# A four-layer graph network on one core: symmetrising the adjacency matrix inside the first product instead of ahead of it

### What is the reference?

```python
h = relu(layernorm(x))                       # over the 128 features
A_norm = relu((A + A.T) * 0.5)
D = A_norm.sum(axis=1)
d = where(D > 0, D ** -0.5, 0)
L = eye(N) - d[:, None] * A_norm * d[None, :]
x = x + relu(L @ (h @ W))                    # layer 0
# layer 1: h = relu(layernorm(x)); attention of h masked by adj == 0
# layer 3 needs: deg = (A+I).sum(0) + (A+I).sum(1) - diag(A+I)
```

### What does the change do?

`prepare` is replaced by `degrees`, which leaves only numbers per node in SBUF, and `product(..., "L0", ...)` by `laplacian`, which does the first product in the transposed form of `spread` and symmetrises each piece of the matrix as it arrives. The host now also lays out: `up` (of each row tile the columns from the diagonal block on, side by side), `lo` (the same of the transposed matrix), `rows` and `adjT` (the matrix and its transpose as 4 x 16 contiguous pieces of 128 x 512) and `x` as contiguous tiles. `h0` and `anorm` are no longer written or read. A second `retire` follows `degrees`. The mask in DRAM and in `attention` changes its order, so that the row of one j is contiguous (`mT[:, j]` in place of `mT[:, :, j]`, L1285). The core of the diff, with the removed functions left out:

```diff
+UPPER = [sum(T - k for k in range(t)) * P for t in range(T + 1)]
+def degrees(prog, io, keep, up_d, lo_d, x_tiles, a_col, wc_t):
+    XR = 3; GROUPS = 4; GT = T // GROUPS; GW = GT * B
...
+        def _(sp):
+            for t in range(T):
+                sp.dma_start(up[:, cut(t)], up_d[:, cut(t)]).then_inc(a_in[t], 16)
+                sp.dma_start(lo[:, cut(t)], lo_d[:, cut(t)]).then_inc(a_in[t], 16)
+                if t >= XR:
+                    sp.wait_ge(stats_own, t - XR + 1)
+                sp.dma_start(xt[:, t % XR], x_tiles[t]).then_inc(x_in[t % XR], 16)
...
+        def _(pool):
+            for g in range(GROUPS):
+                pool.wait_ge(measured, g + 1)
+                pool.tensor_tensor(scale[:, g * GW:(g + 1) * GW], var[:, g * GW:(g + 1) * GW],
+                                   half[:, g * GW:(g + 1) * GW], ALU.pow).then_inc(powered, 1)
+            pool.wait_ge(own, 4)
+            pool.tensor_tensor(keep["dinv"][:, :], small[:, 1], keep["halves"][:, :], ALU.pow).then_inc(powered, 1)
...
+        def _(act):
+            for t in range(T):
+                act.wait_ge(added, t + 1)
+                act.activation(lo[:, cut(t)], up[:, cut(t)], ACT.Relu,
+                               accum_out=sym[:, t:t + 1]).then_inc(relued, 1)
...
+        def _(dve):
+            for t in range(T):
+                dve.wait_ge(a_in[t], 32)
+                dve.tensor_tensor(diag[:, t], up[:, UPPER[t]:UPPER[t] + P], ident[:, :], ALU.mult).then_inc(dia_own, 1)
+                dve.wait_ge(dia_own, t + 1)
+                dve.tensor_tensor(up[:, cut(t)], up[:, cut(t)], lo[:, cut(t)], ALU.add).then_inc(added, 1)
+                dve.wait_ge(x_in[t % XR], 16 * (t // XR + 1))
+                for b in range(B):
+                    last = dve.bn_stats(six[:, t * B + b], xt[:, t % XR, b])
+                last.then_inc(stats_own, 1)
+                if t % GT == GT - 1:      # every fourth tile: 32 bn_aggr, two small ops, measured
...
+            dve.tensor_reduce(keep["dia"][:, :], diag[:, :, :], AX.X, ALU.add).then_inc(own, 1)
+            dve.wait_ge(relued, T)
+            dve.wait_ge(columned, 1)      # then five small ops on 16 columns, gscale and gshift
...
+        def _(pe):
+            for t in range(T - 1):
+                pe.wait_ge(relued, t + 1)
+                for u in range(t + 1, T):
+                    at = UPPER[t] + (u - t) * P
+                    last = pe.matmul(pc[:, u:u + 1], lo[:, at:at + P], ones[:, 0:1], ...)
...
+def laplacian(prog, io, keep, x_tiles, w_d):
+    R = 3; PIECES = CH * T
+    FINISH, ADD, NORMALISE, SCORE = 1, (2, 5, 8, 11), (3, 6, 9, 12), (4, 7, 10, 13)
...
+        def _(sp):
+            def piece(gp):
+                if gp >= R:
+                    sp.wait_ge(a_low, gp - R + 1)
+                    sp.wait_ge(masked, gp - R + 1)
+                    sp.wait_ge(totalled, gp - R + 1)
+                for k, name in enumerate(("rows", "pieces")):
+                    sp.dma_start(raw[:, gp % R, k], io[name][gp // T, gp % T]).then_inc(raw_in[gp % R], 16)
+            for gp in range(PIECES):
+                piece(gp)
+                if gp < T:
+                    features(gp)          # x tile, after g_low of tile gp - 2
+                if gp:
+                    store_mask(gp - 1)    # 64 KB to mT
...
+        def _(act):
+            def total(gp):
+                act.wait_ge(raw_in[gp % R], 32 * (gp // R + 1))
+                for k in range(2):
+                    last = act.activation(raw[:, gp % R, k], raw[:, gp % R, k], ACT.Copy,
+                                          accum_out=parts[:, k, gp % T, gp // T:gp // T + 1])
+                last.then_inc(totalled, 1)
+            def high(gp):                 # after used(gp - 3), summed_a(gp), and fixed on the diagonal
+                act.activation(a_hi[:, gp % R], raw[:, gp % R, 0], ACT.Copy if diagonal(gp) else ACT.Relu)
+            def features(s):              # 8 activations 128x128 with scale and bias: g_hi
+            def finish(c):                # 4 copies of acc to ut, then 8 relus of the projected banks to y
+            def normalise(t):             # ln.scalar (8 activations), stores of x1 and h1
+            total(0)
+            total(1)
+            for gp in range(PIECES):
+                if gp < T:
+                    features(gp)
+                total(gp + 2)
+                high(gp)
+                if gp >= T and gp % T == FINISH:
+                    finish(gp // T - 1)
+                if gp >= T and gp % T in NORMALISE:
+                    normalise(gp // T * CH - CH + NORMALISE.index(gp % T))
+            finish(CH - 1)
+            for j in range(CH):
+                normalise(T - CH + j)
...
+        def _(dve):
+            def add(gp):                  # mask (tensor_scalar to uint8), then rows + columns;
+                                          # on a diagonal piece also max(0) and - 2 deg on the diagonal block
+            def low(gp):
+                dve.wait_ge(a_high, gp + 1)
+                dve.scalar_tensor_tensor(a_lo[:, gp % R], raw[:, gp % R, 0], 0.0, hi, ALU.max,
+                                         ALU.subtract).then_inc(a_low, 1)
+            def features(s):              # 8 tensor_scalar 128x128, then g_lo in one 128x1024
+            def join(t):                  # y + x, statistics; POOL then raises to -0.5
+            def score(t):                 # two products and two sums of 128x1024
+            add(0)
+            for gp in range(PIECES):
+                if gp < T:
+                    features(gp)
+                add(gp + 1)
+                low(gp)                   # then finish, join or score where gp % T says so
+            finish(CH - 1)                # then five small ops: deg3
+            for j in range(CH):
+                join(T - CH + j)
+            for j in range(CH):
+                score(T - CH + j)
...
+        def _(pe):                        # as spread: 24 matmuls a piece, 32 projecting ones a chunk
...
-                                             cols[:, b.par, 0, j:j + 1], mT[:, :, j],
+                                             cols[:, b.par, 0, j:j + 1],
+                                             mT[:, j].rearrange("p (c i) -> p c i", i=P),
...
-        prepare(prog, io, keep, x, adj, wa, wcT)
-        product(prog, io, keep, "l0", io["anorm"], io["h0"], dict(w=w0), "L0",
-                x.rearrange("b (t p) f -> t p b f", p=P))
+        degrees(prog, io, keep, up, lo, x, wa, wcT)
+        prog.retire()
+        laplacian(prog, io, keep, x, w0)
```

More of the change, by code:

```diff
@@ L22 @@
 SPREAD = 40.0
+CH = 4
+CW = N // CH
+RING = 4
 class Tile:
@@ L525, in _ @@
         @block.scalar
         def _(act):
-            def split(t):
-                if t.within(2, T):
-                    act.wait_ge(multiplied, t.n - 1)
-                act.wait_ge(a_in, t.n * 16 + 16)
-                act.activation(a_hi[:, t.par], a_raw[:, :, :], ACT.Copy).then_inc(a_high, 1)
-            split(Tile(0))
-            for s in range(T):
-                act.wait_ge(g_in[s % 4], 16 * (s // 4 + 1))
-                sc = 1.0 if scale is None else scale[:, s:s + 1]
-                act.activation(g_hi[:, s], ring[s % 4][:, :, :].rearrange("p b f -> p (b f)"), ACT.Copy,
-                               scale=sc).then_inc(g_high, 1)
@@ new lines, in _ @@
+            dve.wait_ge(own, 3)
+            dve.scalar_tensor_tensor(safe, total, 0.5, flag, ALU.mult, ALU.add).then_inc(own, 1)
+            dve.wait_ge(own, 4)
+            dve.tensor_scalar(keep["ndeg2"][:, :], safe, -2.0, None, ALU.mult)
+            dve.wait_ge(powered, GROUPS)
+            dve.tensor_tensor(mean[:, :], mean[:, :], scale[:, :], ALU.mult).then_inc(own, 1)
+            dve.wait_ge(powered, GROUPS + 1)
+            dve.wait_ge(own, 5)
+            wide = over(keep["dinv"][:, :], B)
@@ L662, in _ @@
+            split = lambda a: a.rearrange("p (t b) -> p t b", b=B)
+            dve.tensor_tensor(keep["gscale"][:, :, :], split(scale[:, :]), wide, ALU.mult)
+            dve.tensor_tensor(keep["gshift"][:, :, :], split(mean[:, :]), wide, ALU.mult)
+            dve.tensor_scalar(keep["nhd"][:, :], keep["dinv"][:, :], -0.5, None, ALU.mult)
         @block.tensor
         def _(pe):
[L664 to L681 removed]
@@ new lines, in _ @@
+            for k in range(2):
+                pe.matmul(pw[:, k], wide_a[:, k], wct[:, :], start=True, stop=True).then_inc(wa_summed, 1)
+            for t in range(T - 1):
+                pe.wait_ge(relued, t + 1)
+                for u in range(t + 1, T):
+                    at = UPPER[t] + (u - t) * P
+                    last = pe.matmul(pc[:, u:u + 1], lo[:, at:at + P], ones[:, 0:1], start=(t == 0 and u == 1),
+                                     stop=(t == u - 1), skip_group_check=True)
@@ L2264, with pieces, upper @@
     node = _np.argsort(column)
-    lay = {
-        "x": a["x"][:, node],
-        "adj": a["adj"][node][:, node],
```

(12 more changed lines are left out.)

796 lines of the change are left out of this document (315 added, 481 removed).

### Where does the old version spend its time?

One profiled execution on the slowest core, in us unless ns is written; L12 is line 12 of the kernel. 1 busy time (PEld: TensorE's weight loads), 2 busy tenths in 40 slices (PEclk: granted clock), 3 DMA queues, 4 the chain that ended last, 5 costly groups with the idle time before them and its releaser, 6 DMA issues. The chain is left out here.

```text
span 3260.9 us, 39367 instructions
## 1 busy us (share of the span) xinstructions
PE 2769.7 (85%) x14579; PEld 2328.9 (71%) x14579; DVE 1667.9 (51%) x3028; ACT 1309.5 (40%) x2329; POOL 222.8 (7%) x121
## 2 busy tenths in 40 slices
PE   1327999939998996799999999698989895999987
PEld 1215888839998996688887877586868684787753
DVE  3884455446667664322232122488787874422346
ACT  3763222234566553211121111366767674211235
POOL 0230111100110001000000000001010100000000
PEclk9758999969999997899999999899999997999999
DMA  6555343341223312522232221301121125412248
GB/s 265 197 197 206 117 147 122 111 137 40 65 68 93 100 40 66 177 71 71 97 133 69 64 71 65 129 14 39 27 78 26 52 52 161 141 53 87 91 163 303
DMA packets 251407, 342.71 MB, mean 105 GB/s; under 512 B 11856, under 2 KB 177008, under 8 KB 240496
## 3 DMA queue, kind: packets, MB, share of 16 engines
q1 hardware_dynamic: 248944, 336.41, 31.1%
q10 hardware_dynamic: 2304, 4.20, 0.4%
HBM read 218.78 MB, written 121.78 MB: 104 GB/s over the span
## 5 line engine op out<-in xcount | busy, mean ns | idle before, releaser
L985 PE MATMUL l_acc<-l_a_hi,l_g_hi 128*128 128x512 f32 x1536 | 602.3, 392 | 48.4 <-DVE l_g_lo L916 39.3
L985 PE MATMUL l_acc<-l_a_lo,l_g_hi 128*128 128x512 f32 x1536 | 599.2, 390 | 0.0
L985 PE MATMUL l_acc<-l_a_hi,l_g_lo 128*128 128x512 f32 x1536 | 598.9, 390 | 0.0
L908 DVE TENSOR_TENSOR l_a_lo<-l_raw,l_a_hi 128x512 fp32r<-128x512 f32 x192 | 132.7, 691 | 771.0 <-ACT l_a_hi L858 771.0
L1341 PE MATMUL n_acc<-n_hb,n_p 128*128 128x129 f32 x4096 | 484.5, 281 | 47.2 <-DVE n_u L1299 30.9
L1341 PEld LDWEIGHTS n_acc<-n_hb,n_p 128*128 128x128 f32 x4096 | 478.3, 197 | 48.8 <-issue 28.3
L858 ACT ACTIVATE l_a_hi<-l_raw 128x512 fp32r<-128x512 f32 x192 | 121.2, 631 | 853.8 <-PE l_acc L985 817.9
L985 PEld LDWEIGHTS l_acc<-l_a_hi,l_g_hi 128*128 128x128 f32 x1536 | 289.4, 188 | 110.3 <-DVE l_g_lo L916 39.6
L1921 ACT ACTIVATE r_gate<-r_ps,r_bias 128x512 f32<-128x512 f32 (+2 forms) x504 | 297.6, 639 | 109.4 <-PE r_ps L2062 77.8
L1283 DVE SCALAR_TENSOR_TENSOR n_p<-n_e,n_cols,c_mT 128x2048 f32<-128x2048 f32 x128 | 295.9, 2345 | 81.7 <-ACT n_e L1253 60.9
L985 PEld LDWEIGHTS l_acc<-l_a_lo,l_g_hi 128*128 128x128 f32 x1536 | 289.3, 188 | 61.3 <-issue 1.4
(11 more groups left out here) (220 smaller groups left out, 3946.6 us busy)
## 6 DMA issues: line engine op xcount, KB each, us to landing
l_raw<-in_adjT_dram SPq DMA_DIRECT2D x192, 256.0 KB, 2.6
a_sb<-in_adj_dram SPq DMA_DIRECT2D x16, 1024.0 KB, 21.6
anorm<-an SPq DMA_DIRECT2D x16, 1024.0 KB, 3.9
l_a_raw<-anorm SPq DMA_DIRECT2D x16, 1024.0 KB, 6.3
l_hraw<-h SPq DMA_DIRECT2D x32, 512.0 KB, 3.4
z<-l_res SPq DMA_DIRECT2D x64, 256.0 KB, 2.8
m_z<-z SPq DMA_DIRECT2D x16, 1024.0 KB, 5.9
l_ht<-h SPq DMA_DIRECT2D x24, 512.0 KB, 6.7
```

The costliest lines, as they stand in the source:

```text
L908: dve.tensor_tensor(a_lo[:, gp % RING], raw[:, gp % RING], a_hi[:, gp % RING].bitcast(F32), ALU.subtract).then_inc(a_low, 1)
L985: last = pe.matmul(acc[:, b], lhs[:, s, b * D:(b + 1) * D], rhs[:, gp % RING], start=(s == 0 and lhs is g_hi and rhs is a_hi), stop=(s == ...
```

### How fast was the old version?

| | |
|---|---|
| median of 3 runs | 3257.49 us (3253.49 to 3262.22) |
| the profiled execution: its own time | 3262.69 us |
| its span, first to last instruction | 3260.9 us |
| mean granted TensorE clock | 0.936 |
| busy: PE / DVE / ACT / POOL | 85% / 51% / 40% / 7% |
| DMA | 342.71 MB, mean 105 GB/s |

### What was predicted before the run?

PE was taken to bound the first product, while `prepare` kept it waiting for ACT's block copies. Terms 86 + 3 + 14 + 94 + 23 + 285 + 42 = 547 us replace 694, giving about 3110 us, range 3065 to 3190.

### Did it help?

Change in run time: -2.7%.

The changed kernel takes 3169.27 us (median of four runs, 3165.09 to 3172.0) against 3257.89 for the kernel before (four runs, 3253.49 to 3262.22): ratio 0.9728, 95% interval 0.9717 to 0.9739. That is 89 us less, where 147 were forecast (3110 us); the range (3065 to 3190) holds it, but the band of 3080 to 3140 that the likeliest case had for itself does not. The profiled execution has a span of 3170.0 us, against 3260.9 before.

The account below looks back on a forecast made before the run.

Parts of the forecast that it names:

- the likeliest case: Whole kernel: the forecast as summed, about 3110 us, with costs off by some tens of us; chance 0.60.
- the rival of PE alone: Laplacian: transfers land within about 2.7 us, the chain is under 5.44 us a piece, total 3080; chance 0.13.
- slower landings: Laplacian: landings of 5 us make the chain 7.6 us a piece, total 3186; chance 0.12.
- a lower clock: First chunk: gaps of 0.46 us per piece let PE's clock fall, up to 70 us more, 3180; chance 0.05.
- Degrees, 86: The `degrees` stage: DMA leads, DVE lags from about tile 11, then POOL's powers and small products; 86 us.
- To the first matmul, 17 in all: Between `degrees` and the laplacian's first matmul: 3 us for second `retire` and block's start, then 14.
- One piece, 5.9: Laplacian loop: each `low` hangs on the transfer the previous `low` let go, 5.9 us against PE's 5.44.
- Between chunks: Laplacian: PE projects between chunks, taken as 7.7 us, three times, 23 us.
- That pause gives the chain a lead of about 6 us over PE: Later laplacian chunks: the projection between chunks lets the chain get about 6 us ahead of PE.
- The chunks' loss of 8 us each: Later laplacian chunks: 8 us of each lost to PE above 16 x 5.44 = 87; three chunks 285.
- Tail, 42: After the last matmul: copies, projected banks, a relu, four `join`s, then four `score`s; 42 us against 31 before.
- The ring of three on the slower side: Laplacian: landings of 6.9 us make the chain 9.5, total 3304, slower than before from 6.1 us; chance 0.05.

Follow-up runs that it names:

- e1: The changed kernel with ScalarE doing `high(gp)` before `total(gp + 2)`, nothing else changed; 3105.51 us, ratio 0.9533.
- e9: e5 with `features(0)`, `high(0)` and `low(0)` put ahead of the totals and the sum of piece 1; 3095.96 us, ratio 0.9499.
- e5: e1 with a chunk's `finish` moved one iteration earlier, ahead of `total(gp + 2)`; 3097.88 us, ratio 0.95.
- e4: The changed kernel without the second total of each piece, the one over the transposed piece; 3138.76 us, ratio 0.9637.
- e11: e8 with the store of a mask coming three pieces after its load instead of one; 3112.96 us, ratio 0.9553.
- e3: The changed kernel with `finish` one iteration earlier, in the next chunk's first iteration, nothing else; 3168.12 us, ratio 0.9723.
- e8: The changed kernel with four raw buffers instead of three, three kept for the halves, `hn` placed in `ut`; 3131.74 us, ratio 0.9618.

### Why was the prediction right, and where its size was off?

The stage that went, the one that came and the sign were as forecast, and so was the loop that sets the pace. Its size was not: leaving the loop out was priced at 7 + 24 us (the rival of PE alone), and e1 found 8 + 39 in the chunks and 19 more at the boundaries. The range holds the time because it reached to 3190 for slower landings and a lower clock, but neither is the main part of the 59 us above 3110; that it held is in part luck. Point by point:

- *Degrees, 86*: 86.3. The load led to 50 us and DVE lagged from there (26.59 busy of 27 us from 50 to 77); POOL's two powers took 5.43 (extrapolated to 5.4) and 2.90. The early tiles' DVE work, put at 4.4 us, adds up to 4.2 from its parts, which changes nothing, as DMA led there. Between 4 and 62 us the load ran at 386 to 437 GB/s (slices of 2 us), here with one core running. So the trace again disagrees with the limit of 358 that the Trainium skill gives (page "DMA: Bandwidth & Descriptors", section "Where 436 GB/s comes from").
- *To the first matmul, 17 in all*: 19.2. The totals of piece 1, its mask and its sum stood ahead of the first `features` and of `low(0)`; with them behind, in e9, the first matmul came 4.8 us earlier than in e5.
- *One piece, 5.9*: the mechanism was right and is shown by e1, e4 and e11. The size was off: 5.9 to 6.3 in undisturbed later pieces, 6.5 on average in the first chunk, where loads of `x` share the queue and the leg that I put at 3.35 took 3.2 to 4.9, 3.8 in the median. This term is the 9 us of the first chunk.
- *Between chunks*, "I take 7.7, three times": this term was the most off, by 28 us. The 7.7 were read in a stage in which ACT had nothing in hand but the end of the chunk. Here `finish` stands behind `high` and `low` of two pieces of the next chunk, that is behind two more turns of a loop slower than PE, so PE waits 7.6 to 7.8 us; it then projects in 9.1 to 10.0 us instead of 7.3, in stretches with the clock at 0.71 to 0.80. The forecast has 7.7 of the 17 us. But by e3 the wait and the chunk behind it are one account: with the wait gone, the chunk was longer by nearly as much. So the 28 and the 15 us belong together, and they hang on the loop: e1, which changes only its order on ScalarE, took 58 us off the two.
- "*That pause gives the chain a lead of about 6 us over PE*": it did give two pieces, and PE ran without a gap for seven or eight pieces behind each boundary, but they were bought by the wait before it. The chunks' loss of 8 us each was 13 (300.3 against 261.4 with PE alone, in e1).
- *Tail, 42*: 40.5.
- *Rivals.* PE alone (3080): the changed kernel is not in that case, but e5 is nearly, at 3098; its first chunk is 8 us above 16 x 5.44. Slower landings: the leg of 5 us that this rival needs was not reached; it was 3.8 in the median of the first chunk and 3.3 in undisturbed later pieces. The clock: 1.00 in the first chunk, with PE 93.35 of 103.30 us busy, so gaps of 0.6 us a piece on average didn't lower it; behind the waits of 7.6 us at boundaries it was lower. The rule of micro-idles (the Trainium skill, page "TensorE: Matmul & The Clock Gate", section "A second HAM failure mode: psum-queue depth-cycling") isn't borne out by these gaps. In the later chunks the clock fell three times more, to 0.52 to 0.57 for 3 to 4 us, each time soon after PE had been idle for 3.0 to 3.1 us. Its matmuls then start 0.43 us apart, and PE loses some 1.6 us each time, 5 of the 15 that the later chunks lack; how much of it the loop would have hidden is not shown. The ring of three on the slower side: its condition, a landing of 6.1 us, did not come; with the legs that did, the loop through the ring cost 64 us (e1).

Open: the size of the merged transfer's cost and in which pieces it is paid, and what the early `finish` is worth without the total that moved with it; neither was tried further.

### What carries over to other kernels?

Follow a ring's loop through the instruction order of each engine: an instruction for piece n + 2 that stands ahead of the one for piece n ties each piece to the transfer that the previous one released, so that a ring of three, as here, prefetches next to nothing. Before another buffer is paid for, try the order; here two swapped lines gave 64 us, a fourth buffer alone 37, and the queue's own stores had to move too, for 19 more. What a closing step's place is worth can change with the bound: here the earlier `finish` gave 1 to 2 us while the loop was the bound and 4 to 8 when PE was, a difference not far above the noise. Ask it again after each gain.

### What did the runs show of the hardware?

Two transfers of 256 KB issued 0.37 us apart had both landed 3.47 us after the first issue; one of 512 KB took 3.86 at the same place. A wait that the profile puts down to a DMA can be an issuing queue's: in e8 the transfer landed 3.6 us after its issue, and 7.34 us of ACT's idle time were named after it. PE's projection of 64 matmuls took 7.30 us right behind others and 7.4 after idle times of 0.5 to 2.8 us, both with a granted clock of 1.00, and 8.9 to 10.2 after idle times of 2.1 to 8.4, with a granted clock of 0.70 to 0.82; between 2.1 and 2.8 us of idle time it went either way. In one place the pace of the matmuls and the granted clock do not agree: behind 33 us without a matmul, the first dozen of the product came 0.43 us apart, where later ones come 0.23 apart, and the clock's column shows 1.00 there (106.0 to 111.4 us).
